# Routed experts: tokens as the stationary operand of gate and up, hidden products transposed afterwards, and gathered rows released earlier

**Profile.** The page is one execution under the profiler, slowest core; times in us unless marked ns, Lnnn a source line. Parts: engine busy times, 40 slices in busy tenths (PEclk is TensorE's granted clock), DMA queues, the critical chain, the costliest instruction groups (busy, mean ns, idle before and its releaser), DMA issues.

```text
span 1756.2 us, 34469 instructions
## 1 busy us (share of the span) xinstructions
PE 1465.2 (83%) x13736; PEld 1104.3 (63%) x13736; DVE 924.8 (53%) x2427; ACT 489.0 (28%) x1017; POOL 675.2 (38%) x1269
## 2 busy tenths in 40 slices
PE   5789979789987878878878449999478999977998
PEld 3568857557875655665557349988345447744457
DVE  3676654467745425455435514444254665575763
ACT  2321234332122344433434002222232102242011
POOL 2302556621554733166125624332725023521232
PEclk9999999899999999998999669999686899998999
DMA  9000000000002000000000099997201000100000
GB/s 359 11 2 1 1 1 6 5 10 2 1 12 99 1 5 6 2 9 4 3 2 9 4 350 291 286 292 243 84 24 43 0 5 16 42 11 1 1 1 12
DMA packets 44122, 99.03 MB, mean 56 GB/s; under 512 B 8312, under 2 KB 24240, under 8 KB 43088
## 3 DMA queue, kind: packets, MB, share of 16 engines
q1 hardware_dynamic: 35152, 68.01, 11.8%
q0 software_dynamic: 8256, 15.84, 3.1%
q10 hardware_dynamic: 576, 13.25, 1.8%
HBM read 86.78 MB, written 10.29 MB: 55 GB/s over the span
## 4 chain that ended last, share of the span: by engine, by line
PE 53%; DVE 16%; POOL 15%; issue 6%; ACT 5%; DMA 4%; SPq 0%; POOLq 0%; PEld 0%; another core or an unknown queue 0%; DVEq 0%; PEldq 0%
PE bank L775 28%; DVE nmaxw L1489 4%; PE bank L822 4%; PE bank L846 3%; POOL nt_tail L620 3%; POOL M L627 3%; ACT M L1246 3%; POOL rstd_tail L621 3%; PE bank L858 3%; PE bank L873 2%; PE bank L791 2%; DMA W<-in_ed 2%; PE bank L796 2%; DVE M L1503 2%; PE bank L854 1%
## 5 line engine op out<-in xcount | busy, mean ns | idle before, releaser
L775 PEld LDWEIGHTS bank<-xnT_all,W 128*128 128x128 f32 (+1 forms) x2624 | 327.2, 200 | 27.5 <-issue 10.9
L620 POOL TENSOR_SCALAR nt_tail<-rstd_tail,hv_tail 112x1 f32<-112x1 f32 x288 | 104.0, 361 | 618.0 <-DVE rstd_tail L1462 597.8
L775 PE MATMUL bank<-xnT_all,W 128*128 128x112 f32 (+1 forms) x2624 | 334.3, 285 | 7.6 <-DVE slot_all L1700 2.6
L1489 DVE TENSOR_REDUCE nmaxw<-bank 112x4 f32<-112x1500 f32 x96 | 165.3, 1722 | 214.9 <-PE bank L822 214.9
L1246 ACT ACTIVATE M<-bank 125x1344 f32<-125x1344 f32 x96 | 123.9, 1291 | 167.0 <-PE bank L846 167.0
L775 PE MATMUL bank<-W,M 128*112 128x256 f32 (+2 forms) x544 | 148.0, 400 | 14.3 <-DVE x_all L1588 8.4
L775 PE MATMUL bank<-W,xnT_all 128*112 128x512 f32 (+4 forms) x416 | 143.5, 487 | 1.9 <-ACT xnT_all L1258 1.6
L775 PE MATMUL bank<-M,W 128*96 128x128 f32 x1024 | 127.2, 279 | 5.2 <-DMA W<-in_ed 3.7
L775 PEld LDWEIGHTS bank<-M,W 128*96 128x96 f32 x1024 | 119.0, 166 | 17.5 <-DMA W<-in_ed 7.8
L775 PEld LDWEIGHTS bank<-W,M 128*112 128x112 f32 (+2 forms) x544 | 94.2, 192 | 32.2 <-issue 10.2
L721 POOL DMA_INDIRECT M<-xn,M x64 | 62.6, 978 | 132.8 <-PEq L1088 124.7
(11 more groups left out here) (226 smaller groups left out, 2445.9 us busy)
## 6 DMA issues: line engine op xcount, KB each, us to landing
W<-in_eg SPq DMA_DIRECT2D x64, 384.0 KB, 3.8
W<-in_ed SPq DMA_DIRECT2D x64, 192.0 KB, 4.7
y<-M SPq DMA_DIRECT2D x64, 128.0 KB, 4.5
W<-in_wc SPq DMA_DIRECT2D x1, 6672.0 KB, 29.8
W<-in_wa ACTq DMA_DIRECT2D x1, 6152.0 KB, 18.3
W<-in_wa ACTq DMA_DIRECT2D x1, 4096.0 KB, 29.7
W<-in_wb SPq DMA_DIRECT2D x1, 3584.0 KB, 12.3
cx<-in_ctxT SPq DMA_DIRECT2D x16, 187.5 KB
```

Source lines behind the costliest of these rows:

```text
L620: now(pool.tensor_scalar(t, y, y, hv, ALU.mult, ALU.mult))
L775: last = nc.tensor.matmul(out, l, r, start=n == 0, stop=n == len(pairs) - 1)
L1489: L.nmax_ready.by(v.tensor_reduce(L.nmaxw[:, c, 16:128:32], L.four[0:TQ, :, 0:TK], AX_X, ALU.max, negate=True))
```

**Old kernel.**

| quantity | value |
|---|---|
| median of 3 runs | 1763.29 us (1749.97 to 1763.86) |
| profiled execution: time, span | 1758.19 us, 1756.2 us |
| TensorE busy over the span | 1465.2 us (83%) |
| VectorE, ScalarE, GpSimd busy over the span | 924.8, 489.0, 675.2 us |
| window 1120 to 1160 us: TensorE busy, granted clock, DMA busy share, GB/s | 39.86 us, 1.00, 0.95, 290 |
| window 1160 to 1200 us: the same | 39.34 us, 1.00, 0.91, 290 |

**Reference program.**

```python
x_buf = jnp.zeros((E * C + 1, x.shape[1]), x.dtype).at[idx].set(x[tok])
xb = x_buf[:E * C].reshape(E, C, -1)          # E = 64 experts, C = 128 slots, 256 features
g = jnp.einsum('ecd,edf->ecf', xb, w_gate)    # F = 192
u = jnp.einsum('ecd,edf->ecf', xb, w_up)
h = jax.nn.silu(g) * u
y = jnp.einsum('ecf,efd->ecd', h, w_down).reshape(E * C, -1)
```

**Modification.** Gate and up of an expert become one accumulated product with the tokens as the stationary operand and 384 weight columns (192 gate, 192 up) moving. The hidden products then have tokens on the partitions, 128x192 instead of 96x256. TensorE transposes them in two 128x96 blocks into banks 6 and 7, ScalarE copies them out (96x256), and down reads that copy. On ScalarE this copy stands behind the tanh of the next expert. The signal that frees a slot's gathered rows moves from behind down of expert r to behind the issue of gate and up of the same expert, without a wait of its own, and GpSimd waits for it ahead of the copy of the token indices.

```diff
--- before.py
+++ after.py
@@ -431,7 +431,8 @@
         xidx = [work(1).bitcast(U32) for r in range(RING)]
         ey = [work(DM) for r in range(RING)]
         eT = [work(2 * CAP).rearrange("p (c t) -> p c t", c=2) for r in range(2)]
-        eth, eh, ea = [[work(2 * CAP)[0:FH].rearrange("p (c t) -> p c t", c=2) for r in range(2)] for _ in range(3)]
+        eth, eh, ea = [[work(F1) for r in range(2)] for _ in range(3)]
+        ehT = [work(2 * CAP)[0:FH].rearrange("p (c t) -> p c t", c=2) for r in range(2)]
         ring = [W[:, RING0 + r * RING_N:RING0 + (r + 1) * RING_N] for r in range(RING)]
         ewg = [ring[r][:, 0:768].rearrange("p (c n) -> p c n", c=2) for r in range(RING)]
         ewd = [ring[r][0:FH, 768:RING_N].rearrange("p (c n) -> p c n", c=2) for r in range(RING)]
@@ -461,6 +462,7 @@
         L = lanes[0]
         eT_sums, eT_ready, egu_sums, etanh, ea_ready, eh_ready, ey_sums, ey_ready = [
             g.sem for g in (L.xT_sums, L.xnT_ready, L.gu_sums, L.tanh_ready, L.acc_done, L.h_ready, L.down_sums, L.out_taken)]
+        ehT_sums, ehT_ready = lanes[1].gu_sums.sem, lanes[1].h_ready.sem
 
         def restart():
             for g in lane_sems:
@@ -723,11 +725,11 @@
                 gather(r, expert_tokens[:, r:r + 1])
             with pool.Fori(0, E1 // RING - 1) as i:
                 for r in range(RING):
+                    pool.wait_ge(rows_used[r], 1)
+                    pool.sem_clear(rows_used[r])
                     pool.tensor_copy(xidx[r], M[:, bass.ds(i * RING + (tokens0 + RING + r), 1)].bitcast(U32)).then_inc(idx_ready, 1)
                     pool.wait_ge(idx_ready, 1)
                     pool.sem_clear(idx_ready)
-                    pool.wait_ge(rows_used[r], 1)
-                    pool.sem_clear(rows_used[r])
                     gather(r, xidx[r])
 
             def fetch(L, b, ks):
@@ -1082,38 +1084,43 @@
                     last = nc.tensor.transpose(bank[:, c * 128:(c + 1) * 128], xg[r][:, c * 128:(c + 1) * 128], ident)
                 last.then_inc(eT_sums, 1)
 
-            def free_rows(r, i):
-
-                pe.wait_ge(eT_ready, i * RING + r + 1)
+            def free_rows(r):
+
                 nc.tensor.nop().then_inc(rows_used[r], 1)
 
             def expert_gate_up(r, i, n):
 
                 pe.wait_ge(eT_ready, i * RING + RING * (n - 1) + r + 1)
                 pe.wait_ge(ew_in[r], i * 32 + 32 * n)
-                bank = banks[2 + r % 2]
-                for m in range(4):
-                    last = mm(bank[0:FH, m * 128:(m + 1) * 128],
-                              [(ewg[r][:, c, m * FH:(m + 1) * FH], eT[r % 2][:, c, :]) for c in range(2)])
-                last.then_inc(egu_sums, 1)
+                mm(banks[2 + r % 2][:, 0:2 * F1], [(eT[r % 2][:, c, :], ewg[r][:, c, :]) for c in range(2)]).then_inc(egu_sums, 1)
+
+            def turn_hidden(r, i):
+                pe.wait_ge(eh_ready, i * RING + r + 1)
+                for c in range(2):
+                    last = nc.tensor.transpose(banks[6 + r % 2][0:FH, c * CAP:(c + 1) * CAP], eh[r % 2][:, c * FH:(c + 1) * FH], ident)
+                last.then_inc(ehT_sums, 1)
 
             def down(r, i, n):
-                pe.wait_ge(eh_ready, i * RING + RING * (n - 1) + r + 1)
-                last = mm(banks[4 + r % 2][:, 0:DM], [(eh[r % 2][:, c, :], ewd[r][:, c, :]) for c in range(2)])
+                pe.wait_ge(ehT_ready, i * RING + RING * (n - 1) + r + 1)
+                last = mm(banks[4 + r % 2][:, 0:DM], [(ehT[r % 2][:, c, :], ewd[r][:, c, :]) for c in range(2)])
                 last.then_inc(ey_sums, 1)
 
             turn_rows(0, 0, 1)
             expert_gate_up(0, 0, 1)
             turn_rows(1, 0, 1)
             with pe.Fori(0, E1 // RING - 1) as i:
+                free_rows(0)
                 for r in range(RING):
                     expert_gate_up((r + 1) % RING, i, 1 + (r + 1) // RING)
+                    if r + 1 < RING:
+                        free_rows(r + 1)
+                    turn_hidden(r, i)
                     turn_rows((r + 2) % RING, i, 1 + (r + 2) // RING)
                     down(r, i, 1)
-                    free_rows(r, i)
             for r in range(RING):
                 if r + 1 < RING:
                     expert_gate_up(r + 1, E1 // RING - 1, 1)
+                turn_hidden(r, E1 // RING - 1)
                 if r + 2 < RING:
                     turn_rows(r + 2, E1 // RING - 1, 1)
                 down(r, E1 // RING - 1, 1)
@@ -1373,8 +1380,12 @@
 
             def expert(r, i):
                 act.wait_ge(egu_sums, i * RING + r + 1)
-                nc.scalar.activation(eth[r % 2], banks[2 + r % 2][0:FH, 0:256].rearrange("p (c t) -> p c t", c=2),
-                                     ACT.Tanh, scale=0.5).then_inc(etanh, 1)
+                nc.scalar.activation(eth[r % 2], banks[2 + r % 2][:, 0:F1], ACT.Tanh, scale=0.5).then_inc(etanh, 1)
+
+            def hidden_turned(r, i):
+                act.wait_ge(ehT_sums, i * RING + r + 1)
+                nc.scalar.activation(ehT[r % 2], banks[6 + r % 2][0:FH, 0:2 * CAP].rearrange("p (c t) -> p c t", c=2),
+                                     ACT.Copy).then_inc(ehT_ready, 1)
 
             def output(r, i):
                 act.wait_ge(ey_sums, i * RING + r + 1)
@@ -1390,10 +1401,12 @@
                         expert(r + 1, i)
                     else:
                         expert(0, i + 1)
+                    hidden_turned(r, i)
                     output(r, i)
             for r in range(RING):
                 if r + 1 < RING:
                     expert(r + 1, E1 // RING - 1)
+                hidden_turned(r, E1 // RING - 1)
                 output(r, E1 // RING - 1)
             barrier(act)
 
@@ -1724,7 +1737,7 @@
                 v.tensor_copy(eT[r % 2], banks[r % 2][:, 0:256].rearrange("p (c t) -> p c t", c=2)).then_inc(eT_ready, 1)
 
             def hidden(r, i):
-                gate, up = [banks[2 + r % 2][0:FH, n * 256:(n + 1) * 256].rearrange("p (c t) -> p c t", c=2) for n in range(2)]
+                gate, up = [banks[2 + r % 2][:, n * F1:(n + 1) * F1] for n in range(2)]
                 v.wait_ge(etanh, i * RING + r + 1)
                 v.scalar_tensor_tensor(ea[r % 2], eth[r % 2], 1.0, gate, ALU.add, ALU.mult).then_inc(ea_ready, 1)
                 v.wait_ge(ea_ready, i * RING + r + 1)
```

**Predicted.** TensorE, with a new wait for ScalarE's copy, was to bound the expert loop at 1.30 + 1.07 + 0.87 = 3.24 us a round at most. With 64 x (3.18 - 2.93) = 16 us more, 1779 us was predicted, range 1763 to 1791.

**Effect.** Run time went up by 0.55%.

| | before | with the change |
|---|---|---|
| median (lowest to highest, 16 runs each) | 1758.8 us (1743.89 to 1763.86) | 1768.55 us (1758.19 to 1774.79) |
| ratio, 95% interval | 1 | 1.0055 (1.0034 to 1.0075) |
| profiled execution: time, span | 1758.19, 1756.2 us | 1763.95, 1761.8 us |

The interval is 6 to 13 us of 1758.8. The two profiled executions differ by only 5.6 us. The changed one reaches the loop 2.1 us later, its loop is 13.3 us longer, and behind the loop, in code that the change doesn't touch, it is 9.8 us shorter, with more of TensorE's clock granted there.

What follows compares the result with a forecast made beforehand.

Steps and rivals of the forecast that it cites:

- the term for that trip: Expert loop, gate and up to down: 0.20 + 0.33 tanh + 0.38 copy + 0.16 = 1.07 us instead of 0.44.
- TensorE's work falls from 2.83 to 2.61 us: Expert-loop round: gate and up fall from 1.74 to 1.30 us, the two new transposes add 0.22.
- The new wait is for ScalarE's copy: Before down: it needs the turned products copied out by ScalarE, 0.38 us, with only 0.22 us of rows' transposes between.
- the tanh of the next expert makes the copy late: On ScalarE: tanh starts 0.20 us after the matmul following gate and up, takes an estimated 0.33, then the copy runs.
- The round becomes 3.18 us, at the least 3.1 and at the most 3.24: Expert-loop round: at most 1.30 + 1.07 + 0.87 = 3.24 us; at least 3.1 if ScalarE operations overlap a little.
- the weight load: TensorE, between the release after ScalarE's copy and down: an estimated 0.1 us.
- 64 rounds of 0.25 us more, 16 us: Whole loop over 64 experts: 64 x (3.18 - 2.93) = 16 us more.
- The waits for weights go: Expert loop: TensorE's small waits for weights, within the 2.93 us average round, vanish since less is asked of the DMA.
- The rival that the prediction named: Expert loop: copy hidden, round at DMA limit 2.93 x 0.95 = 2.78 us, kernel about 1754 us; no separate chance given.
- The earlier gathers buy nothing: Expert loop: with the waits for weights gone, gathering rows earlier gains nothing; no separate size given.

**Why the prediction was right about the direction and too high in size.**

**The main cause.** The change shortens TensorE's work per expert and puts a trip over ScalarE on its path that it can't fill. TensorE transposes the hidden products, ScalarE copies them out, and only then can down (the expert's last product) start. In the changed kernel 0.85 us lie between the start of the transposes and down, and TensorE has 0.44 us of matmuls for them (two pairs of transposes), so it stands for 0.41 us. Gate and up save 0.44 us a round, the new transposes take 0.22, the wait 0.41, and down takes 0.10 longer after it (1.13 us against 1.03 for its four matmul records): an undisturbed round went from 2.83 to 3.11 us, the mean one from 2.95 to 3.14, and the expert loop from 211.2 to 224.5 us. What shows the cause is a kernel with the same work and the transposes moved between the two halves of the next gate and up, so that more matmuls lie ahead of down: its undisturbed round is 2.60 us, its loop 210.9 us, its ratio to the kernel before 0.9998 (0.9966 to 1.003). It also has the copy ahead of the tanh on ScalarE; that alone left the round at 3.11 us. The transposes as such are therefore not the cost; their place is.

**The step that failed** is the term for that trip. The prediction let down start 1.07 us after gate and up, with the tanh of the next expert and then the copy in full, one behind the other. The runs showed 0.85 us and 0.10 us of longer down, with the copy bound by its own input and not by the tanh. The other steps follow in order.

**TensorE's work falls from 2.83 to 2.61 us: right.** In the kernel with the transposes inside gate and up, where nothing was waited for, 2.60 us were measured, with gate and up as 2 x 384 columns in 1.30 us.

**The new wait is for ScalarE's copy: right. That the tanh of the next expert makes the copy late: wrong.** The prediction added tanh and copy, 0.33 + 0.38 us behind 0.20. With the tanh ahead, the copy starts 0.43 us after the transposes start; with the copy put first it starts after 0.42, and the kernel's median is the same 1768.55 us. The tanh starts at 0.20, and the copy only 0.23 us behind it although the tanh's record lasts 0.33: the records of two ScalarE operations overlap. In the other order the tanh starts 0.28 us behind a copy whose record lasts 0.38. The Trainium skill ("Perfetto Trace Analysis", Optimizing Scalar/DVE Operations) says that part of a profiled duration, the acknowledgement of the write, overlaps with the next instruction; these traces agree in that about 0.10 us do, and don't show what that part is. Adding durations of back-to-back operations counts it twice. The time that the copy does wait for is that of its own input: 0.22 us of transposes and 0.20 us until ScalarE reads them.

**The round becomes 3.18 us, at the least 3.1 and at the most 3.24: the term that was too large.** Measured were 3.11 undisturbed. Down came 0.85 us after the transposes instead of 1.07. Of the 0.22 us between, 0.10 was the overlap on ScalarE. Another 0.10 was the weight load, for which the prediction gave no source: it is not in front of the first matmul in the records but shows in down itself (its four matmul records take 1.13 us after a wait, 1.03 without one), so it was placed wrongly but not saved.

**64 rounds of 0.25 us more, 16 us: 13.3 us for the loop, and in part by luck.** From 1080 to 1200 us a round took 3.12 us, which by the same formula gives 64 x (3.12 - 2.93) = 12 us. But from VectorE's first copy of gathered rows to its last the loop grew only from 199.4 to 209.8 us, by 10.4: up to the ninth copy both kernels took the same, 36.7 and 36.5 us, in a stretch where both wait for DMA. The other 2.7 us came at the end of the loop, where 11.2 us from the last copy to the first gather of the last phase became 13.9; the prediction had no term for either.

**The waits for weights go: mostly.** The DMA share fell from 0.95 to 0.87 in the same 40 us, and the mean round is within 0.03 us of the undisturbed 3.11 instead of 0.1 above. The rival that the prediction named, a hidden copy and a round of 2.78 us at the limit of the DMA engines, did not come with the change; with the transposes inside gate and up the copy was hidden and the mean round was 2.89 us at a DMA share of 0.96 to 0.98.

**The earlier gathers buy nothing: right for the kernel before, not quite with the transposed products.** Alone, the earlier release left the loop at 211.1 us against 211.2. With the transposed products and the release at its old place, TensorE's weight load waited for gathered rows 31 times in 120 us and the loop took 227.3 us instead of 224.5. That is one trace each, and the timed ratios of the two kernels, 1.0027 (1.0 to 1.0054) and 1.0055 (1.0034 to 1.0075), don't separate them. Whether the release helps the whole kernel stays open.

**The sum.** 1779 us were predicted from a kernel at 1763.29; its median over 16 runs was 1758.8, and the change came to 1768.55 us, +9.75 (6 to 13 by the interval), where 16 were predicted. So 4.5 of the 10.45 us between 1779 and 1768.55 come from the starting point alone, 2.7 from a loop that grew by 13.3 and not by 16, and the rest from outside the loop. The 13.3 us of the loop lie at the upper end of the interval. What stands behind the loop is the same code, but it took 522.0 us before and 512.2 us after in the profiled executions, and 519.8 to 522.8 us in those of the four other kernels. In the 25 us that begin 100 us behind the first gather of the last phase the granted clock was 0.52 before and 0.86 with the change. Of the 16 runs with the change, 8 took 1758 to 1766 us at a mean clock of 0.934 to 0.939, and 8 took 1771 to 1775 us at 0.927 to 0.931: the median of 1768.55 lies between the two groups, where no run is. An estimate from the traces, the first gather at 1249.6 us and then the 522.0 us that the kernel before took behind its own, is a span of 1771.6 us, that of the slower group. Such differences are as large as the effect, and no run here shows that the change influences them. The loop's own length is the safer measure.

**What to carry to other kernels.**

Before an operation is split into "transpose, copy out, use", count from the trace how much independent work TensorE has between the transpose and the use: here the trip took 0.85 us and 0.44 us stood in it, and that cost more than the saved matmul columns gave. Fewer columns help only if the trip is covered, for example by issuing the transposes inside the next expert's accumulation; and even then the gain ends at the next limit, here the DMA engines at 96% to 98%. Time a chain from starts, not by adding durations, because a record can reach past the start of the next.

**What the runs showed of the hardware that was not expected.**

- Two transposes into another bank can stand between the two matmuls of an open accumulation group at no cost that shows: a half of gate and up takes 0.65 us to the transposes and these 0.22 us to the other half, and gate and up in one piece take 1.30 us.
- Two ScalarE operations back to back started 0.23 us apart where the first one's record lasts 0.33 us, and 0.28 us apart where it lasts 0.38.
- With TensorE's busy time down from 39.9 to 36.7 of 40 us its granted clock stayed at 1.00, the full 2.4 GHz, in every window from 1080 to 1200 us, so the added waits cost nothing more.
